# Attention scores as 32-row-tiled fp32 matmuls, with one mask matmul per bank

**Profile.** One profiled execution on the slowest core, in us unless ns is written; L12 is line 12 of the kernel. 1 busy time (PEld: TensorE's weight loads), 2 busy tenths in 40 slices (PEclk: granted clock), 3 DMA queues, 4 the chain that ended last, 5 costly groups with the idle time before them and its releaser, 6 DMA issues.

```text
span 2075.0 us, 32399 instructions
## 1 busy us (share of the span) xinstructions
PE 1890.8 (91%) x9724; PEld 1560.6 (75%) x9725; DVE 1000.1 (48%) x1641; ACT 676.9 (33%) x1437; POOL 326.2 (16%) x410
## 2 busy tenths in 40 slices
PE   8998999998998999999489999499989998999992
PEld 3897787876886888888367777388868777898971
DVE  2233554555455444555244555534355554545665
ACT  1210322233323323343122332344433233334441
POOL 0000000000040222222110110400000061434430
PEclk9999999999999999999779999699999999999995
DMA  7000000001023443535710001000050004545566
GB/s 306 0 0 0 1 0 0 0 1 41 1 92 142 153 152 106 192 147 187 261 48 1 0 0 41 1 1 0 1 208 1 0 1 124 188 145 174 198 210 228
DMA packets 75302, 173.89 MB, mean 84 GB/s; under 512 B 16192, under 2 KB 22496, under 8 KB 69600
## 3 DMA queue, kind: packets, MB, share of 16 engines
q1 hardware_dynamic: 63968, 141.45, 19.1%
q0 software_dynamic: 11264, 31.53, 4.5%
HBM read 150.87 MB, written 22.08 MB: 83 GB/s over the span
## 4 chain that ended last, share of the span: by engine, by line
PE 80%; DVE 10%; DMA 3%; issue 3%; ACT 2%; POOL 1%; DVEq 1%; SPq 1%; ACTq 0%; POOLq 0%
PE PS L577 31%; PE PS L878 16%; PE PS L898 9%; PE PS L840 8%; PE PS L581 5%; PE PS L635 5%; PE PS L690 4%; DVE R L1277 2%; DMA WC<-in_e_gu 1%; DVE SC L1408 1%; PE PS L589 1%; DVE SC L1340 1%; DVE XL L1415 1%; DVE WE L1603 1%; DVE stat L1260 1%
## 5 line engine op out<-in xcount | busy, mean ns | idle before, releaser
L878 PE MATMUL PS<-WE,XE 128*128 128x512 f32 (+1 forms) x1944 | 401.2, 364 | 8.7 <-DVE WE L1603 7.3
L878 PEld LDWEIGHTS PS<-WE,XE 128*128 128x128 f32 x1944 | 343.3, 191 | 51.0 <-issue 9.5
L577 PE MATMUL PS<-XH,GU 128*128 128x512 f32 x864 | 280.9, 394 | 12.8 <-DVE XL L1415 9.6
L581 PE MATMUL PS<-CST,SC 128*128 128x128 f32 (+1 forms) x1213 | 181.9, 287 | 81.9 <-DVE SC L1306 33.8
L581 PEld LDWEIGHTS PS<-CST,SC 128*128 128x128 f32 (+1 forms) x1213 | 150.8, 151 | 114.1 <-issue 52.6
L898 PE MATMUL PS<-WE,XE 128*128 128x512 f32 (+1 forms) x855 | 213.7, 401 | 13.3 <-DVE WE L1603 7.5
L1603 DVE TENSOR_TENSOR WE<-WC,WE 128x704 fp32r<-128x704 f32 (+2 forms) x144 | 191.6, 1371 | 65.7 <-ACT WE L1113 43.3
L840 PE MATMUL PS<-DN,HID 128*128 128x512 f32 x840 | 202.3, 390 | 3.4 <-DVE HID L1587 3.2
L577 PEld LDWEIGHTS PS<-XH,GU 128*128 128x128 f32 x864 | 164.3, 190 | 49.0 <-DVE XL L1415 9.9
L898 PEld LDWEIGHTS PS<-WE,XE 128*128 128x128 f32 (+1 forms) x855 | 157.4, 190 | 46.8 <-DVE WE L1603 8.2
L840 PEld LDWEIGHTS PS<-DN,HID 128*128 128x128 f32 x840 | 157.3, 188 | 37.5 <-DVE HID L1587 5.0
(11 more groups left out here) (201 smaller groups left out, 2269.8 us busy)
## 6 DMA issues: line engine op xcount, KB each, us to landing
WC<-in_e_gu SPq DMA_DIRECT2D x16, 2048.0 KB, 8.7
WC<-in_e_gu SPq DMA_DIRECT2D x32, 704.0 KB, 4.3
WC<-in_e_d SPq DMA_DIRECT2D x16, 1024.0 KB, 7.2
WC<-in_e_d SPq DMA_DIRECT2D x16, 512.0 KB, 4.1
WAB<-ytok SPq DMA_DIRECT2D x8, 1024.0 KB, 12.2
WAB<-in_s_w SPq DMA_DIRECT2D x1, 5632.0 KB, 16.6
WAB<-in_base_gu SPq DMA_DIRECT2D x1, 4096.0 KB, 23.0
xrows<-SC SPq DMA_DIRECT2D x16, 256.0 KB, 2.6
```

The costliest lines, as they stand in the source:

```text
L577: last = nc.tensor.matmul(out, lhsT, rhs, start=n == 0, stop=n == len(pairs) - 1)
L581: return nc.tensor.transpose(out, src, ident if ident_ is None else ident_)
L878: last = nc.tensor.matmul(PS[:, 2 * blk + part, 0:bw], lhsT, rhs, start=k == 0 and m == 0, stop=k == KC - 1 and m == 2)
```

**Starting point.**

| what | us |
|---|---|
| median of three runs | 2073.22 (2072.37 to 2077.57) |
| span of the profiled execution | 2075.0 |
| TensorE busy / weight loads / VectorE / ScalarE, whole span | 1890.8 / 1560.6 / 1000.1 / 676.9 |
| attention of layer 2, 270 to 320 us: TensorE / VectorE / ScalarE busy of 50.00 | 50.00 / 27.59 / 17.18 |
| attention of layer 3, 1150 to 1200 us: TensorE / VectorE / ScalarE busy of 50.00 | 48.53 / 23.34 / 13.29 |
| score products (line 690), 512 instructions in the trace, all of the span | 126.6 |
| mask products (line 692), 1100 to 1300 us, 96 instructions in the trace | 21.7 |

**Reference program.**

```python
# attention of layer 2; layer 3 adds the causal mask
q, k, v = (qkv[:, :, 0], qkv[:, :, 1], qkv[:, :, 2])          # [b, s, 16 heads, 32]
scores = jnp.einsum('bthd,bshd->bhts', q, k) * softmax_scale
attn = jax.nn.softmax(scores, axis=-1)
ctx = jnp.einsum('bhts,bshd->bthd', attn, v)
...
# layer 3
scores = jnp.where(causal, scores, -jnp.inf)
```

**Patch.** The queries are written once, without the mask, and each score product contracts only the 32 partitions of its own head. A unit no longer takes the four heads of one group but two heads of each of two groups; of the four products, neighbours lie on different strips of 32 partitions and write into different banks. In the causal layer the mask is written first, by one product for the two heads of each bank, and the scores are added onto it. The rest follows the new order of heads.

```diff
-        qz = WAB[:, 8192:12288].rearrange("p (g h n) -> p g h n", g=NG, h=HPG)
+        qT = chunks(WAB[:, 8192:9216])
...
+        def head(n, slot):
+            pair, rows = n % NG // 2, n % 2
+            return 2 * pair + slot % 2, 2 * rows + slot // 2
+
+        def slots_of(ap, n):
+            pair, rows = n % NG // 2, n % 2
+            first = HEADS * (n // NG) + 2 * HPG * pair
+            both = ap[:, first:first + 2 * HPG].rearrange("p (h r) -> p r h", h=2)
+            return both[:, 2 * rows:2 * rows + 2, :]
...
                     w = P * keys(causal_, t)
-                    for h in range(HPG):
-                        out = two_banks(n)[:, h, 0:w]
-                        last = nc.tensor.matmul(out, qz[:, g, h, P * t:P * t + P], kT[:, g, 0:w], start=True, stop=not causal_)
-                        if causal_:
-                            last = nc.tensor.matmul(out[:, P * t:P * t + P], identb[:, :], causalb[:, :], start=False, stop=True)
+                    if causal_:
+                        for r in range(2):
+                            nc.tensor.matmul(two_banks(n)[:, 2 * r:2 * r + 2, P * t:P * t + P], identb[:, :],
+                                             causalb[:, :].unsqueeze(1).to_broadcast([P, 2, P]), start=True, stop=False, skip_group_check=True)
+                    for h in range(2):
+                        for r in range(2):
+                            g, q = head(n, 2 * r + h)
+                            rows = slice(HD * q, HD * q + HD)
+                            last = nc.tensor.matmul(two_banks(n)[:, 2 * r + h, 0:w], qT[rows, g, P * t:P * t + P], kT[rows, g, 0:w],
+                                                    start=not causal_, stop=True, skip_group_check=causal_)
...
-                        v.scalar_tensor_tensor(qz[:, g, :, :], PS[:, g // 2, PIX * (g % 2):PIX * (g % 2) + PIX].unsqueeze(1).to_broadcast([P, HPG, PIX]),
-                                               small(A["qb"], g), headmask.unsqueeze(2).to_broadcast([P, HPG, PIX]),
-                                               ALU.add, ALU.mult).then_inc(s["qe"], 1)
+                        v.tensor_scalar(qT[:, g, :], PS[:, g // 2, PIX * (g % 2):PIX * (g % 2) + PIX], small(A["qb"], g), None,
+                                        ALU.add).then_inc(s["qe"], 1)
...
-                    own(v.reduce_max(mx[:, c], two_banks(n)[:, :, 0:P * keys(causal_, t)], AX))
-                    v.tensor_scalar(nm[:, c], mx[:, c], -SCALE, None, ALU.mult).then_inc(s["nm"], 1)
+                    own(v.reduce_max(slots_of(mx, n), two_banks(n).rearrange("p (r h) n -> p r h n", h=2)[:, :, :, 0:P * keys(causal_, t)], AX))
+                    v.tensor_scalar(slots_of(nm, n), slots_of(mx, n), -SCALE, None, ALU.mult).then_inc(s["nm"], 1)
```

More of the change, by code:

```diff
@@ L680, in scores @@
                 def scores(b, n):
-                    t, g = n // NG, n % NG
+                    t = n // NG
                     if n == 0:
@@ L715, in mixes @@
                         for hh in range(2):
-                            c = HD * (HPG * g + 2 * f + hh)
+                            group, q = head(n, 2 * f + hh)
+                            c = HD * (HPG * group + q)
                             last = product(PS[:, 6, c:c + HD], [(PT[:, f, hh, j, :], V[:, j, c:c + HD])
@@ L1003, in exps @@
                     for h in range(HPG):
-                        c = HPG * n + h
+                        g, q = head(n, h)
+                        c = HEADS * t + HPG * g + q
                         last = nc.scalar.activation(PR[:, n % 2, h, 0:w], two_banks(n)[:, h, 0:w], ACT.Exp,
@@ L1329, in tops @@
                     dve.wait_ge(s["s"], HEAD + 2 * NG * b + n + 1)
-                    c = slice(HPG * n, HPG * n + HPG)
-                    own(v.reduce_max(mx[:, c], two_banks(n)[:, :, 0:P * keys(causal_, t)], AX))
-                    v.tensor_scalar(nm[:, c], mx[:, c], -SCALE, None, ALU.mult).then_inc(s["nm"], 1)
+                    own(v.reduce_max(slots_of(mx, n), two_banks(n).rearrange("p (r h) n -> p r h n", h=2)[:, :, :, 0:P * keys(causal_, t)], AX))
+                    v.tensor_scalar(slots_of(nm, n), slots_of(mx, n), -SCALE, None, ALU.mult).then_inc(s["nm"], 1)
                 def flipped(b, n):
```

**Estimate beforehand.** The prediction took TensorE to set the pace in the two attention stages. Gross gain 36 us, less 6 us for switches and 5 us for VectorE, left 25 us net: 2048 us, range 2030 to 2066.

**Effect.** Change in run time: +0.97%.

The changed kernel is slower: 2097.16 us median of seven runs (2085.23 to 2109.89) against 2074.75 us of seven (2072.37 to 2082.71), 22.4 us more. The ratio estimated over these runs is 1.0097 with a 95% interval of 1.0063 to 1.013. The seven times follow the mean granted TensorE clock of their executions: 2085.23 us at 0.929 and 2087.11 us at 0.931, up to 2109.89 us at 0.918. In 19 runs of the kernel before that were made beside the first experiments it was 0.948 to 0.956.

What follows compares the result with a forecast made beforehand.

Steps and rivals of the forecast that it cites:

- 25 us of gain: Both attention stages: net gain of 25 us, from 36 us gross less 6 us for switches and 5 us for VectorE.
- TensorE sets the pace: Both attention stages: TensorE fills the 4.34 us that one unit of four heads takes in the chain of waits.
- Five slots of 216 ns for a unit's scores in place of eight: Unit's scores: neighbouring products overlap by one half only, 1.08 us, 0.65 us less per unit.
- 0.1 us a unit for going from the whole array to strips and back: Attention units: switching may empty the array twice a unit; allowed 0.1 us a unit, 6 us in all.
- 21 us gained in layer 2, 15 in layer 3, 5 lost to VectorE: Attention stages: 32 units save 21 us; causal wide units 12, narrow 3; full VectorE in images' first units loses 5.
- The way to a slower kernel, strips that do not overlap, at 2081 us: Attention scores keep 216 ns halves; switches cost 0.2 us a unit against 5 us saved on masks; slower had chance 0.06.
- The 5 us put there for the masks: Causal stage, in the case without overlap: 5 us saved as two wider masks of 0.16 us each replace four.

**Why the prediction was wrong.**

**The main cause.** TensorE's granted clock. With score products on 32 rows (a strip of the array), TensorE spends far longer at half clock in both attention stages: the stages' mean clock went from 0.98 to 0.90 and from 0.89 to 0.82, a loss of 45.6 us by length times missing clock, which is more than the shorter scores gain. With all four score products of a unit (four heads for 128 query tokens) put on the same 32 rows, 1.92 us of scores a unit against 1.73 before the change, the kernel took 2238.1 us and the stages ran at 0.75 and 0.74; with the same products on all 128 rows, 1.73 us a unit, it took 2068.09 us and they ran at 0.96 and 0.90. With only a small strip product added to each unit of the kernel before, so that TensorE goes to strips and back, the stages kept 0.97 and 0.89.

**The step that failed.** The prediction took every duration from stretches at full clock and summed 25 us of gain, as if the clock belonged to the stretch and not to the work put into it; a loss of clock stood in the sum at nothing. The kernel became 22.4 us slower instead. In the kernel before, the clock was 1.00 in the steady images, and its fall at the first wait was over in a few us: at 225 to 232 us the mean was 0.76 and from 232 us to 240 us 1.00. After the change the same fall lasted until 248 us, with TensorE busy 8.00 of 8.00 us. With layer 2's scores as short as after the change but left on 128 rows (160 keys in place of 256), the means were again 0.76 and 1.00, and the stage was 16.2 us shorter than in the changed kernel; so it is the rows, and not the shorter scores, that delayed the recovery.

**TensorE sets the pace: right.** That is also why the clock costs so much: with all scores on one strip, the stages were 149.5 us longer than with all scores on 128 rows, and length times missing clock was 145 us larger. An estimated 24 us of the 149.5 are the way to strips and back, which the 128-row run does not go; so a us of missing clock cost about 0.86 us.

**Five slots of 216 ns for a unit's scores in place of eight: a miss that hardly shows.** The prediction held that instructions start in order, and so let only the second half of one product overlap the first half of the next. The strips overlap better than that. Products of two strips start 7 ns apart, and a unit's scores take four slots. Across strips they did not keep the order of issue: with the two products of each strip issued one after the other, where in-order starts need seven slots (1.5 us), a unit's scores still took 1.07 us. At the start of an image, where two units' scores stand together, all four strips work and sixteen instruction records take 1.09 us in place of 3.45.

**0.1 us a unit for going from the whole array to strips and back: too small.** Scores and value products went from 1.73 + 1.70 to 1.06 + 1.90 us a unit. Four slots are 0.86 us, so the switches cost 1.06 + 1.90 - 0.86 - 1.70 = 0.40 us, an estimate. A two-column strip product put ahead of the scores of the kernel before cost 0.50 us a unit, its own time included. The Trainium skill says, in "TensorEngine Tiling (Array Packing)", Key Properties, that a change of the tiling mode drains TensorE; the trace agrees, with these numbers.

**21 us gained in layer 2, 15 in layer 3, 5 lost to VectorE: about right at full clock.** An undisturbed image of layer 2, from one image's first scores to the next one's, went from 352.32 - 286.98 = 65.3 us to 415.67 - 354.55 = 61.1 us, 17 us for four. A causal unit with 128 keys was put at 1.17 us and takes 0.97. TensorE's waits for the transposes' copies and for the exponentials, from 215 to 1600 us, rose from 15.7 + 4.7 to 21.9 + 7.2 us, 8.7 in all. From the stages, the gain without the loss of clock is an estimate of 34 us if a us of missing clock costs one us, and 28 us at 0.86; either is above the 25 forecast. So the sum of the work was not what failed.

**The way to a slower kernel, strips that do not overlap, at 2081 us: wrong on both counts.** They do overlap, and with all scores on one strip, where nothing overlaps, the kernel took 2238.1 us with the clock as it fell. (The 5 us put there for the masks are also too many: two masks of 0.16 us in place of four of 0.11 are 0.12 us less a unit, 3.8 us for 32.)

The Trainium skill advises, in "TensorE: Matmul & The Clock Gate", Why this matters for your kernels, to keep the clock by leaving no idle gaps between matmuls. By that rule alone, filling TensorE's wait for the first exponentials would have kept the clock up. With eight 128-row products put into that wait in the changed kernel, TensorE was busy 4.00 of 4.00 and 6.92 of 7.00 us, and the clock still fell to 0.50 by 232 us; the measurement decides.

What stays open: why the clock falls with few rows, and how it depends on them. Runs with all scores on 32, 64 and 128 rows show the order (2238.1, 2200.41 and 2068.09 us) and not a law; those on 32 and 64 rows also tile the array, and no run shows how much of the step to 128 rows is the tiling itself. The changed kernel's times also spread more than before (2085.23 to 2109.89 us), with the clock; when exactly a fall comes was not explained.

**What to carry to other kernels.**

A tiled product can take less time in the chain of waits (1.06 us in place of 1.73 here) and still make the kernel slower, because TensorE's granted clock can fall with the rows that the products engage (stages at 0.75 and 0.74 with scores on 32 rows, at 0.96 and 0.90 on 128). Before a row-tiled product replaces one on all 128 rows, look at the granted clock of the stretch, at how the kernel gets it back after a wait, and at how much full-row work is left there. To find such a loss, compare length times missing clock stage by stage; to prove it, keep the time of the product and change only its rows.

**What the runs showed of the hardware that was not expected.**

- A granted clock of 1.00 fell to 0.50 in the middle of unbroken work: with score products on 32 rows, TensorE was busy 13.00 of 13.00 us in the stretch that ends with the fall, and 20.00 of 20.00 us at 0.50 behind it.
- A product on 32 rows takes no less time than one on 128. Eight records took 1.92 us with all of them on one strip and 1.73 us with all on 128 rows; eight records on 128 rows put behind a small strip product took 1.92 us too, so the difference goes with the switch. The Trainium skill says, in "TensorE: Matmul & The Clock Gate", Why this matters for your kernels, that a single product on 32 rows takes the same time as one on 128; the trace agrees.
- The order of issue of the strips made no difference: with the two products of a strip one after the other, sixteen records took 1.10 us, against 1.09 with neighbours on different strips. With that order a unit's scores took 1.07 us, not the seven slots of 216 ns of an in-order start, so products of different strips did not start in the order of issue.
